# A recurrent and gated-MLP block on eight cores: the first tile opened by halves of its tokens

## The chip, the cores and the metric

The kernel runs on all 8 NeuronCores of one Trainium2 chip. Each core works on its own 4096 tokens, with no communication between cores. The metric is the device time of the slowest core, in microseconds.

## The reference

```python
xn = _layernorm(x, axis=-1)                      # x: (2, 16384, 1024) f32
# s: recurrent branch
u  = einsum('bld,ed->ble', xn, W_in) + b_in
h  = scan over l:  h = exp(lambda_log) * h + gamma * u
s  = einsum('bld,ed->ble', h, W_out) + b_out + xn
# g: gated MLP, int weights / 127
gate, up = xn @ w_gate.T, xn @ w_up.T            # hidden 3072
g  = silu((silu(gate) * up) @ w_down.T)
out = x + s * g
```

## The kernel before

A core's 4096 tokens are 8 tiles of 512; 256 warm-up tokens ahead of them (tile k=0) give the scan its starting state. x is normalised token-wise (tokens on partitions) to `xnb` in f16 and transposed to `xnbT` (features on partitions). Tile k then runs: gate and up projections in 12 groups `g` of 256 hidden units each, the recurrent input projection, the scan, the output projection, the down projection, and a combination with x. From tile 2 on the gate and up matmuls use seven products of half-size blocks in place of eight, and need sums of weight blocks. Tile 1 computes plainly, and while it does, VectorE (`weight_sums(g)`, lines 798 to 805) and GpSimd (`weight_diff(g)`, line 1228) make these sums from the weights that stand in SBUF, and ScalarE's queue stores them (`store_sums`, line 616).

The order on each engine is written out by hand; each engine runs its own program and waits on semaphores. What matters here is the opening, tile k=1:

- SyncE issues x in four pieces of 128 tokens, 512 KB each (line 1109), then the weights of groups 0 to 3, 1 MB each (`load_first`, line 1112, `LEAD = 4`). Each later group's load waits for the sums of the group four before it (`s_sd`), and from group 6 on for a free one of six slots. A group's 1 MB holds four blocks in the order A11, A12, A22, A21.
- ScalarE issues six small transfers (eps, identity, lambda, gamma, the input bias, the mask; lines 693 to 696), waits for eps, loads the table of the square root with a dummy activation (698), and for each piece j takes the root (565) and normalises (580). Then a dummy activation loads the silu table (702), and `tr_evict` copies blocks 0 and 2 of the transposed tile out of PSUM (588). In each group it computes two silus (610) and issues the store of the sums.
- VectorE makes the statistics of piece j (747, 758), and then the reciprocal and the negated mean of piece j - 1 (`rstd`, 765 and 767); after the loop those of piece 3, and `tr_evict`, blocks 1 and 3 (774). Then `weight_sums(g)` and the products of silu and up (965) of each group.
- TensorE waits for the identity, transposes 4 x 8 blocks of 128 x 128 (`transpose_first`, 293) into four PSUM banks, and signals each bank after piece 3. `plain_group(g)` (365) then does four accumulations (gate and up, two halves each) of 8 matmuls over 512 tokens. Groups alternate between banks 0 to 3 and 4 to 7, so group 1 needs the banks of the transposes evicted, and group 2 those of group 0. The warm-up tokens are transposed (305) before group 7; the input projection of tiles 0 and 1 (338) comes before group 8.
- GpSimd issues larger loads that convert types or are needed later: the warm-up x (1301), the output bias (1304), and after `weight_diff(4)` the input weights, f32 to bf16 (`winT`, 1306). `weight_diff(4)` waits for the store of group 0's sums.

## Time and profile before

| | before |
|---|---|
| median of 3 runs | 1165.48 us (1162.33 to 1167.23) |
| profiled execution | 1165.33 us |
| its span on the slowest core (2) | 1163.6 us |
| spans of all cores | 1155.6 to 1163.6 us |
| TensorE busy (matmuls) | 1122.7 us, 96% |
| VectorE, ScalarE, GpSimd busy | 68%, 31%, 57% |
| DMA | 256.09 MB, mean 220 GB/s |

The times in the rows count from the first instruction of the core. PE is TensorE, DVE is VectorE, ACT is ScalarE, POOL is GpSimd, SP is SyncE; a q behind the name is its sequencer, which issues transfers. L365 is line 365 of the kernel. In a timeline a row gives start, length, engine, line, operation, output and inputs, the count of merged instructions, and in brackets the idle time before it and what ended it.

### The profile page before, as it was taken

The page shows a single profiled execution, that of the slowest core. Times are in us where ns is not written, and L with a number is a line of the kernel's source. Part 1 is how long each engine was busy: PE and PEld are TensorE (multiplying, and loading weights), DVE is VectorE, ACT ScalarE, POOL GpSimd, SP SyncE. Part 2 cuts the span into 40 slices and gives each one's busy share as a digit, 9 for nine tenths or more (in the row PEclk, how much of TensorE's full clock was granted, in tenths as well). Part 3 has the DMA queues.
Part 4 walks back from the last instruction along what each step waited for, and adds up shares of the span by engine and source line. Part 5 has one row for each costly group of instructions (what it writes and reads, how often), then busy time and mean ns, then how long its engine had stood idle before and what let it go on. Part 6 is the DMA issues. An engine that isn't in the chain of part 4 may idle for free.

```text
span 1163.6 us, 23086 instructions; the slowest of 8 cores (1155.6 to 1163.6 us)
## 1 busy us (share of the span) xinstructions
PE 1122.7 (96%) x7544; PEld 734.1 (63%) x7544; DVE 788.3 (68%) x1042; ACT 365.3 (31%) x687; POOL 664.4 (57%) x576
## 2 busy tenths in 40 slices
PE   3999999889999999999999999999999999999997
PEld 2454445776448864588546884488744886468843
DVE  4474857788776667766767667766677667776663
ACT  3153033222333323333223333333233331433311
POOL 3261168565076853587464862758535885458736
PEclk9999999999999999999999999999999999999999
DMA  8999960978567886588567785768855786758723
GB/s 246 262 285 251 312 174 11 261 242 264 134 231 219 255 252 200 193 249 254 195 197 235 258 281 145 248 217 256 281 156 198 246 250 220 217 208 256 234 83 127
DMA packets 86933, 256.09 MB, mean 220 GB/s; under 512 B 36384, under 2 KB 36384, under 8 KB 81568
## 3 DMA queue, kind: packets, MB, share of 16 engines
q1 hardware_dynamic: 82128, 231.24, 63.5%
q0 software_dynamic: 2096, 13.89, 5.4%
q10 hardware_dynamic: 2592, 9.48, 2.0%
q8 instruction: 63, 1.03, 0.4%
q14 instruction: 54, 0.44, 0.1%
HBM read 223.39 MB, written 28.31 MB: 216 GB/s over the span
## 4 chain that ended last, share of the span: by engine, by line
PE 85%; DMA 5%; DVE 4%; DVEq 2%; issue 2%; POOLq 1%; ACT 1%; SPq 1%; ACTq 0%
PE pb L385 38%; PE pb L496 18%; PE pb L338 9%; PE pb L365 7%; PE pb L440 6%; PE pb L476 4%; DMA wbuf<-wd_t 3%; PE pb L430 2%; DVE guT L781 1%; DMA xbuf<-xe 1%; DVE u L976 1%; DVEq L854 1%; DMA wbuf<-sums 1%; DVEq L984 1%; POOLq L1293 0%
## 5 line engine op out<-in xcount | busy, mean ns | idle before, releaser
L385 PE MATMUL pb<-tsum,wbuf 128*128 128x256 f16 x2688 | 320.8, 273 | 1.5 <-DMA wbuf<-sums 1.3
L385 PEld LDWEIGHTS pb<-tsum,wbuf 128*128 128x128 f16 x2688 | 261.4, 98 | 34.6 <-issue 2.0
L385 PE MATMUL pb<-xnbT,wbuf 128*128 128x256 f16 x2016 | 250.4, 272 | 10.2 <-DVE u L976 8.2
L385 PEld LDWEIGHTS pb<-xnbT,wbuf 128*128 128x128 f16 x2016 | 195.9, 98 | 39.0 <-issue 15.0
L1292 POOL TENSOR_TENSOR c<-c,s_sb 128x512 bf16<-128x512 bf16 x64 | 95.1, 1486 | 165.5 <-ACT c L690 156.5
L1241 POOL TENSOR_TENSOR wbuf<-wbuf 128x1024 f16<-128x1024 f16 x77 | 163.7, 2126 | 8.4 <-DMA wbuf<-wgb_t 7.0
L1249 POOL TENSOR_TENSOR hbT<-c,silu 128x256 f16<-128x256 f32 x84 | 56.4, 671 | 175.8 <-ACT silu L624 175.8
L624 ACT ACTIVATE silu<-c 128x256 bf16<-128x256 f32 x252 | 104.5, 415 | 138.1 <-DVE c L976 135.0
L976 DVE SCALAR_TENSOR_TENSOR c<-pb,pu 128x512 f32<-128x512 f32 x168 | 116.1, 691 | 19.5 <-PE pb L385 16.6
L781 DVE TENSOR_TENSOR_SCAN guT<-lam_sb,carry,guT 128x512 bf16<-128x512 f32 x64 | 100.2, 1601 | 25.4 <-ACT guT L599 24.9
L496 PE MATMUL pb<-wbuf,hbT 128*128 128x512 f16 x504 | 112.2, 379 | 4.3 <-DMA wbuf<-wd_t 3.5
L976 DVE SCALAR_TENSOR_TENSOR pu<-pb,pu 128x512 f32<-128x512 f32 x84 | 58.0, 690 | 85.4 <-ACT pu L630 81.8
L624 ACT ACTIVATE silu<-pb 128x256 bf16<-128x256 f32 x84 | 32.3, 384 | 221.8 <-PE pb L385 197.1
L1294 POOL TENSOR_TENSOR xbuf<-xbuf,c 128x512 f32<-128x512 f32 x64 | 89.9, 1404 | 9.9 <-issue 1.0
L496 PEld LDWEIGHTS pb<-wbuf,hbT 128*128 128x128 f16 x504 | 49.0, 98 | 64.9 <-issue 6.6
L365 PE MATMUL pb<-xnbT,wdfull 128*128 128x512 f16 x384 | 86.3, 388 | 1.4 <-ACT xnbT L588 1.4
L338 PE MATMUL pb<-xnbT,hbT 128*128 128x512 f16 x384 | 83.9, 379 | 0.0
L496 PE MATMUL pb<-wdfull,hbT 128*128 128x512 f16 x336 | 74.8, 379 | 0.0
L976 DVE SCALAR_TENSOR_TENSOR c<-pb,u 128x512 f32<-128x512 f32 x84 | 58.1, 692 | 20.0 <-issue 16.1
L365 PEld LDWEIGHTS pb<-xnbT,wdfull 128*128 128x128 f16 x384 | 38.2, 100 | 48.7 <-issue 5.6
L976 DVE SCALAR_TENSOR_TENSOR u<-pb,pu 128x512 f32<-128x512 f32 x84 | 58.1, 692 | 14.2 <-issue 12.5
L599 ACT ACTIVATE guT<-pb,bgam_sb,gam_sb 128x512 bf16<-128x512 f32 x64 | 49.8, 777 | 57.0 <-PE pb L338 57.0
(118 smaller groups left out, 1332.0 us busy)
## 6 DMA issues: line engine op xcount, KB each, us to landing
wbuf<-sums SPq DMA_DIRECT2D x84, 768.0 KB, 5.8
wbuf<-wgb_t SPq DMA_DIRECT2D x84, 512.0 KB, 5.6
wbuf<-wd_t SPq DMA_DIRECT2D x21, 1536.0 KB, 10.0
wbuf<-wga_t SPq DMA_DIRECT2D x84, 256.0 KB, 5.2
out<-xbuf SPq DMA_DIRECT2D x31, 512.0 KB, 7.9
wdfull<-wgu_t SPq DMA_DIRECT2D x12, 1024.0 KB, 18.0
xbuf<-xe SPq DMA_DIRECT2D x6, 2048.0 KB, 13.0
sums<-wbuf ACTq DMA_DIRECT2D x12, 768.0 KB, 15.9
```

The lines of the kernel that those rows point to most:

```text
L338: ins = eng.matmul(pb[b0 + ec % 2][:, 0:tw], w[:, at + ec * 128:at + ec * 128 + 128], rhs, start=(kc == 0), stop=(kc == NK - 1))
L365: ins = eng.matmul(bank[i][:, :], w[:, col:col + 128], xnbT[:, kc * T:(kc + 1) * T], start=(kc == 0), stop=(kc == NK - 1))
L385: ins = eng.matmul(bank[:, half * 256:half * 256 + 256], w[:, half * 512 + kc * 128:half * 512 + kc * 128 + 128], rhs(kc), start=(first an ...
L440: ins = eng.matmul(bank[:, 0:512], a(c), b(c), start=(first and c == 0), stop=(c == 3), skip_group_check=True)
L496: ins = eng.matmul(pb[bank + m][:, 0:512], a(c, m), b(c), start=(first and c == 0), stop=(c == 11), skip_group_check=True)
L624: eng.activation(silu[:, col:col + 256], src[:, 0:256], AF.Silu, scale=scale).then_inc(s_a, 1)
L781: eng.tensor_tensor_scan(buf[:, ec * tw:(ec + 1) * tw], lam_sb[:, ec:ec + 1].broadcast_to([128, tw]), buf[:, ec * tw:(ec + 1) * tw], init, ...
L976: eng.scalar_tensor_tensor(dst[:, :], bank[:, :], HSC, u[:, :], ALU.mult, ALU.add).then_inc(s_d, 1)
L1241: eng.tensor_sub(slot(G, S4), slot(G, A12), slot(G, S2)).then_inc(s_s4, 1)
L1249: eng.tensor_mul(h4[:, i, 1, c + 1], c22[:, 256:512], silu[:, 768:1024]).then_inc(s_l, 1)
L1292: eng.tensor_mul(gslab[i % 4][:, 0:w], gslab[i % 4][:, 0:w], s_sb[:, blk])
L1294: eng.tensor_add(xbuf[p][:, blk], xbuf[p][:, blk], gslab[i % 4][:, 0:w]).then_inc(s_comb, 1)
```

## The change

The first tile is opened by halves of its tokens:

- SyncE: x pieces 0 and 1, the identity, the first half of group 0's weights (A11 and A12), x pieces 2 and 3, the second half, then groups 1 to 3 as before.
- VectorE: the reciprocal of piece j directly behind its statistics. The evictions of the first half of the tokens follow the reciprocal of piece 2, those of the second half the reciprocal of piece 3.
- ScalarE: the eps constant is written by GpSimd's memset in place of a transfer. The evictions of the first half of the tokens come between pieces 1 and 2. The silu table and the four remaining small transfers follow the evictions of the second half.
- TensorE (`start_up`): transposes of pieces 0 and 1; banks 0 and 1 of group 0 for the first 256 tokens; transposes of piece 2; banks 2 and 3 for these tokens; transposes of piece 3; all four banks for the other 256 tokens. 64 matmuls of 256 columns stand in place of 32 of 512.
- The sums of group 0 on VectorE and GpSimd wait for both halves of the weights.

```diff
@@ -26,6 +26,7 @@
 HSC = 2.0 ** -14
+EPS = 1e-5
@@ -107,7 +108,6 @@
     ident_h = di("ident", [128, 128], F16)
-    eps_h = di("epsv", [128, 1])
     out_h = nc.dram_tensor("out", [NT * T, D], F32, kind="ExternalOutput").ap()
@@ -182,6 +182,7 @@
     s_eps, s_id, s_set, s_bout = sem("s_eps"), sem("s_id"), sem("s_set"), sem("s_bout")
+    s_w0a = sem("s_w0a")
     s_win, s_wout = sem("s_win"), sem("s_wout")
@@ -208,8 +209,8 @@
-    n_tr = lambda k, q: q + 1 if k == 1 else 5 + q
-    n_tev = lambda k, i: i + 1 if k == 1 else 3
+    n_tr = lambda k, q, h=1: 4 * h + q + 1 if k == 1 else 9 + q
+    n_tev = lambda k, i, h=1: 2 * h + i + 1 if k == 1 else 5
     n_ln = lambda k, j: j + 1 if k == 1 else 5 + j if k == 0 else 4 * k - 1 + j
@@ -285,17 +286,53 @@
+    def tr_dst(q, h):
+        return xnbT[:, q * D:(q + 1) * D].rearrange("p (c t) -> p c t", t=T)[:, :, h * 256:(h + 1) * 256]
+    def tr_src(q, h):
+        return pbh[4 + q][:, :].rearrange("p (c t) -> p c t", t=T)[:, :, h * 256:(h + 1) * 256]
     def tensor_prog(eng):
-        def transpose_first():
-            for j in range(4):
-                eng.wait_ge(s_ln, n_ln(1, j))
-                for kc in range(NK):
-                    ins = eng.transpose(
-                        pbh[4 + kc // 2][:, (kc % 2) * T + j * 128:(kc % 2) * T + (j + 1) * 128],
-                        xnb[:, j * D + kc * 128:j * D + (kc + 1) * 128],
-                        ident_sb[:, :])
-                    if j == 3 and kc % 2 == 1:
-                        ins.then_inc(s_tr, 1)
+        def transpose_first(j):
+            eng.wait_ge(s_ln, n_ln(1, j))
+            for kc in range(NK):
+                ins = eng.transpose(
+                    pbh[4 + kc // 2][:, (kc % 2) * T + j * 128:(kc % 2) * T + (j + 1) * 128],
+                    xnb[:, j * D + kc * 128:j * D + (kc + 1) * 128],
+                    ident_sb[:, :])
+                if j % 2 == 1 and kc % 2 == 1:
+                    ins.then_inc(s_tr, 1)
+        def first_half(i, h):
+            lo, hi = (F_A21, F_A22) if i >= 2 else (F_A11, F_A12)
+            for kc in range(NK):
+                if i == 0 and kc % 2 == 0:
+                    eng.wait_ge(s_tev_v if kc % 4 else s_tev_a, n_tev(1, kc // 4, h))
+                w = first(0, hi if kc >= 4 else lo)
+                col = (i % 2) * 512 + (kc % 4) * 128
+                ins = eng.matmul(
+                    pb[i][:, h * 256:(h + 1) * 256], w[:, col:col + 128],
+                    xnbT[:, kc * T + h * 256:kc * T + (h + 1) * 256],
+                    start=(h == 0 and kc == 0), stop=(kc == NK - 1),
+                    skip_group_check=True)
+            if h == 1:
+                ins.then_inc(s_p, 1)
+        def start_up():
+            eng.wait_ge(s_id, 16)
+            transpose_first(0)
+            transpose_first(1)
+            eng.wait_ge(s_w0a, 16)
+            first_half(0, 0)
+            first_half(1, 0)
+            transpose_first(2)
+            eng.wait_ge(s_w1[0], n_w1(0))
+            first_half(2, 0)
+            first_half(3, 0)
+            transpose_first(3)
+            for i in range(4):
+                first_half(i, 1)
@@ -358,8 +395,6 @@
                 for kc in range(NK):
-                    if g == 0 and i == 0 and kc % 2 == 0:
-                        eng.wait_ge(s_tev_v if kc % 4 else s_tev_a, n_tev(1, kc // 4))
                     w = first(g, hi if kc >= 4 else lo)
@@ -530,8 +565,7 @@
-        eng.wait_ge(s_id, 16)
-        transpose_first()
+        start_up()
         for k in range(1, NT + 1):
@@ -544,7 +578,8 @@
                     project_in(1)
-                plain_group(g)
+                if g:
+                    plain_group(g)
             if k >= KW:
@@ -582,10 +617,10 @@
-        def tr_evict():
+        def tr_evict(h):
             for q in (0, 2):
-                eng.wait_ge(s_tr, n_tr(1, q))
-                eng.copy(xnbT[:, q * D:(q + 1) * D], pbh[q + 4][:, :]).then_inc(s_tev_a, 1)
+                eng.wait_ge(s_tr, n_tr(1, q, h))
+                eng.copy(tr_dst(q, h), tr_src(q, h)).then_inc(s_tev_a, 1)
@@ -690,17 +725,16 @@
-        eng.dma_start(eps_sb[:, :], eps_h[:, :]).then_inc(s_eps, 16)
-        eng.dma_start(ident_sb[:, :], ident_h[:, :]).then_inc(s_id, 16)
+        eng.wait_ge(s_eps, 1)
+        eng.activation(dummy_sb[:, :], eps_sb[:, :], AF.Sqrt)
+        for h in range(2):
+            for j in (2 * h, 2 * h + 1):
+                sqrt(1, j, 1)
+                ln_apply(1, j)
+            tr_evict(h)
+        eng.activation(dummy_sb[:, :], eps_sb[:, :], AF.Silu)
         for src, dst in ((ll_h, ll_sb), (gam_h, gam_sb), (bin_h, bin_sb), (mask_h, mask_sb)):
             eng.dma_start(dst[:, :], src[:, :]).then_inc(s_set, 16)
-        eng.wait_ge(s_eps, 16)
-        eng.activation(dummy_sb[:, :], eps_sb[:, :], AF.Sqrt)
-        for j in range(4):
-            sqrt(1, j, 1)
-            ln_apply(1, j)
-        eng.activation(dummy_sb[:, :], eps_sb[:, :], AF.Silu)
-        tr_evict()
         for k in range(1, NT + 1):
@@ -768,10 +802,10 @@
-        def tr_evict():
+        def tr_evict(h):
             for q in (1, 3):
-                eng.wait_ge(s_tr, n_tr(1, q))
-                eng.tensor_copy(xnbT[:, q * D:(q + 1) * D], pbh[q + 4][:, :]).then_inc(s_tev_v, 1)
+                eng.wait_ge(s_tr, n_tr(1, q, h))
+                eng.tensor_copy(tr_dst(q, h), tr_src(q, h)).then_inc(s_tev_v, 1)
@@ -799,6 +833,8 @@
                 eng.wait_ge(s_st[g % 4], 16 * (g // 4))
+            if g == 0:
+                eng.wait_ge(s_w0a, 16)
             eng.wait_ge(s_w1[g % NFIRST], n_w1(g))
@@ -1019,10 +1055,9 @@
             aggr(1, j, 1)
-            if j:
-                rstd(1, j - 1, 1)
-        rstd(1, 3, 1)
-        tr_evict()
+            rstd(1, j, 1)
+            if j >= 2:
+                tr_evict(j - 2)
         for k in range(1, NT + 1):
@@ -1104,10 +1139,11 @@
-        for j in range(4):
+        def load_rows(j):
             r0 = WARM + j * 128
                           xe[r0:r0 + 128, :]).then_inc(s_x1[j], 16)
         def load_first(g):
@@ -1144,7 +1180,14 @@
-        for g in range(LEAD):
+        load_rows(0)
+        load_rows(1)
+        eng.dma_start(ident_sb[:, :], ident_h[:, :]).then_inc(s_id, 16)
+        eng.dma_start(first(0, F_A11, 2), wgu_t[0:128, 0:2 * SLOT]).then_inc(s_w0a, 16)
+        load_rows(2)
+        load_rows(3)
+        eng.dma_start(first(0, F_A22, 2), wgu_t[0:128, 2 * SLOT:4 * SLOT]).then_inc(s_w1[0], 16)
+        for g in range(1, LEAD):
             load_first(g)
@@ -1224,6 +1267,8 @@
                 eng.wait_ge(s_st[g % 4], 16 * (g // 4))
+            if g == 0:
+                eng.wait_ge(s_w0a, 16)
             eng.wait_ge(s_w1[g % NFIRST], n_w1(g))
@@ -1295,6 +1340,7 @@
+        eng.memset(eps_sb[:, :], EPS).then_inc(s_eps, 1)
         for g in range(NG):
@@ -1393,7 +1439,6 @@
         "ident": np.eye(128, dtype=np.float16),
-        "epsv": np.full((128, 1), 1e-5, dtype=np.float32),
     }
```

## Rows read from the trace of the kernel before

**Rows 1.** spans and granted clock of the cores; two of them.

```profile
core 2: 1163.6 us, clock 0.999
...
core 4: 1162.6 us, clock 0.999
```

**Rows 2.** timeline of TensorE, 0 to 200 us; four of its rows.

```profile
12.73 1.01 PE L293 MATMUL pb<-ident_sb,xnb 128*128 128x128 f16 x8 [12.73 <-ACT xnb L580]
...
21.74 51.44 PE L365 MATMUL pb<-xnbT,wdfull 128*128 128x512 f16 x224 [1.40 <-ACT xnbT L588]
...
73.91 7.07 PE L365 MATMUL pb<-xnbT,wdfull 128*128 128x512 f16 x32
80.82 7.43 PE L338 MATMUL pb<-s_sb,winT 128*128 128x256 f16 x64
```

**Rows 3.** chain of waits, 0 to 34 us: start, length, what.

```profile
2.46 11.31 DMA xbuf<-xe
...
20.49 0.20 ACT dummy_sb L702
20.69 0.91 ACT xnbT L588
```

**Rows 4.** timeline of VectorE, 0 to 60 us.

```profile
7.11 1.29 DVE L747 BATCH_NORM_STATS2 stats<-xbuf 128x6 f32<-128x512 f32 x2 [7.11 <-DMA xbuf<-xe]
...
9.34 1.29 DVE L747 BATCH_NORM_STATS2 stats<-xbuf 128x6 f32<-128x512 f32 x2 [0.66 <-DMA xbuf<-xe]
...
10.82 0.14 DVE L765 RECIPROCAL rstd<-sq 128x1 f32<-128x1 f32 x1
...
11.44 1.29 DVE L747 BATCH_NORM_STATS2 stats<-xbuf 128x6 f32<-128x512 f32 x2 [0.24 <-DMA xbuf<-xe]
...
13.86 1.29 DVE L747 BATCH_NORM_STATS2 stats<-xbuf 128x6 f32<-128x512 f32 x2 [0.56 <-DMA xbuf<-xe]
...
20.02 1.29 DVE L774 COPY xnbT<-pb 128x1024 f16<-128x1024 f16 x2 [2.23 <-PE pb L293]
...
21.98 2.45 DVE L805 TENSOR_TENSOR wbuf<-wbuf,wdfull 128x1024 f16<-128x1024 f16 x1
```

**Rows 5.** timeline of ScalarE, 0 to 60 us.

```profile
2.48 1.66 ACTq L696 DMA_DIRECT2D gam_sb<-gam  x1
...
7.36 1.28 ACT L698 ACT_TABLE_LOAD   x1 [7.36 <-DMA eps_sb<-epsv]
...
8.77 0.29 ACT L565 ACTIVATE sq<-mv,eps_sb 128x1 f32<-128x1 f32 x1
11.35 1.24 ACT L580 ACTIVATE xnb<-xbuf,negmr,rstd 128x1024 f16<-128x1024 f32 x1 [2.28 <-DVE negmr L767]
...
20.60 1.91 ACT L588 COPY xnbT<-pb 128x1024 f16<-128x1024 f16 x2
```

**Rows 6.** line 365's matmuls and weight loads in stretches of 3 us.

```profile
21.74:24.74 3.00, 3.00 (x8) 1.05 (x9) 1.00 0.98 382
...
27.74:30.74 3.00, 3.00 (x16) 1.35 (x15) 1.00 0.99 295
```

**Rows 7.** timeline of VectorE on core 1.

```profile
5.92 1.28 DVE L747 BATCH_NORM_STATS2 stats<-xbuf 128x6 f32<-128x512 f32 x2 [5.92 <-DMA xbuf<-xe]
```

**Rows 8.** DMA view of core 2, 0 to 20 us.

```profile
DMA packets 1753, 4.59 MB, mean 230 GB/s; under 512 B 942, under 2 KB 942, under 8 KB 1454
```

**Rows 9.** timeline of GpSimd: its first work behind four constants.

```profile
17.77 2.12 POOL L1228 TENSOR_TENSOR wbuf<-wdfull 128x1024 f16<-128x1024 f16 x1 [17.07 <-DMA wdfull<-wgu_t]
```

**Rows 10.** DMA view at 49.6 to 50 us: issue, size, us to landing.

```profile
wdfull<-wgu_t SPq DMA_DIRECT2D x1, 1024.0 KB, 21.6
```

**Rows 11.** waits of core 4's TensorE, 60 to 80 us: total, times, longest.

```profile
PE pb L365 <- DMA wdfull<-wgu_t: 1.9, 1, 1.9
```

**Rows 12.** DMA view at 44.1 to 44.6 us, the input weights' issue.

```profile
winT<-win_t POOLq DMA_DIRECT2D x1, 2048.0 KB, 25.6
```

**Rows 13.** all engines by stretches; last two: DMA share, GB/s.

```profile
33.00:36.00 3.00, 3.00 (x16) 1.37 (x14) 1.53 (x3) 0.60 (x1) 0.00 (x0) 1.00 1.03 106
```

## The prediction

> **What bounds the kernel now.** I read the span and clock of each core first: core 2 is the slowest, 1163.6 us, and core 4 has 1162.6, both at a clock of 0.999 [rows 1]. The profiled execution took 1165.33 us, so 1.7 us lie around the span; the median of the runs is 1165.48, practically the same. Then the timeline of TensorE: nothing but transposes before 21.74 us, and from there 224 matmuls without a hole, then the rest of tile 1 [rows 2]. After its first matmul TensorE bounds the kernel, with 96% of the span busy; the start is therefore paid one to one, as long as nothing later waits for a transfer. The chain of waits says what the start consists of [rows 3]: the transfer of x up to 13.8 us, the last quarter's statistics, normalisation and transposes, then a dummy activation of ScalarE (20.49) and its eviction (20.69). In the matmul windows the reader sees the second cost: 8 matmuls of 512 columns in 3 us after 21.74, 16 in 3 us after 27.74 [rows 6]. The pace doubles between them: the lower of the two clock levels (1.2 GHz, 0.427 us for 512 columns) lasts until about 27.7, 6 us after the dense work began (the clock column of this view reads 1.00 all the time, the counts don't). That is 14 matmuls, each 0.21 us longer, 3.0 us. At the full level one takes 0.216: (51.44 - 3.0) / 224. The first group ends at 21.74 + 32 x 0.216 + 3.0 = 31.6 us.
>
> **The change, part by part** (core 2, its own rows).
>
> *Statistics of a quarter finished before the next one begins.* x0 starts VectorE at 7.11 (1.29 us for two passes) and ScalarE's root runs 8.77 to 9.06, but the reciprocal stands behind the statistics of x1 and starts at 10.82 [rows 4, 5]. Now it goes first: 9.15, both small operations to 9.55, normalisation 9.70 to 10.94 (1.24 us) where it began at 11.35 [rows 5]. x1 is there at 9.34, VectorE is free at 9.55: passes to 10.84, aggregate to 11.1, root to 11.5, two small ones to 12.0, normalisation 12.15 to 13.4. Transposes follow 0.14 us later and take 1.01 [rows 2]: 13.5 to 14.5.
>
> *Eps set on the chip.* The table load waited for the eps transfer until 7.36 and the root came at 8.77, some 0.1 us after VectorE's aggregate [rows 4, 5]. Its gain is 0 to 0.1 us now. Its worth is that no later x would be held up by it if x came earlier. The memset goes to a GpSimd that is idle until 17.77 [rows 9], so it costs nothing.
>
> *First evictions.* ScalarE evicts blocks 0 and 2 of the first half. A whole block took about 0.95 us (1.91 for two [rows 5]); for a half the bounds are 0.5 and 0.95, and I take 0.55, since a copy scales with its elements: 13.9 to 15.0. VectorE's blocks 1 and 3 stand behind the third quarter's reciprocal, in its program order. That quarter now follows 512 KB of weights, so it takes the slot of the present x3: start at 13.86 instead of 11.44 [rows 4]. Passes to 15.15, aggregate to 15.45, root to 15.85 (ScalarE is free at 15.0), two small ones to 16.3, then two evictions; whole ones took 0.65 (1.29 for two [rows 4]), a half costs 0.35 to 0.65, I take 0.4: 16.4 to 17.2. **So TensorE's dense work starts at 16.9, not at 14.6 when its first two operands are there**: behind the waiting first half stand all its later transposes, so nothing fills this hole.
>
> *Matmuls by halves.* 64 of 256 columns instead of 32 of 512. The extra weight loads are hidden: 64 matmuls of 256 columns with their own load each took 7.4 us in a later stage, 0.115 us each, where half of 0.216 would be 0.108 [rows 2]; bounds 0 to 0.4 us, I take 0.1. First halves of banks 0 and 1 from 16.9 at the lower clock, 14 x 0.213 = 3.0, to 19.9; transposes of quarter 2 (normalised by 17.7) to 20.9; banks 2 and 3, whose weights land at about 17.8, where the whole 1 MB does now (17.77 [rows 9]): 16 more. The clock rose 6 us after the dense start in the present kernel, and one event gives no spread; I take 5, between 3.5 and 6, because 16 transposes and the first matmuls now run shortly ahead of it. With the rise at 21.9 these end at 23.1. x3 lands at about 16.1, VectorE is free at 17.2, so its normalisation is done by 21.0; transposes to 23.6. Then a hole until ScalarE's copy of block 0 (0.6 us) is done: 24.2. Block 2 comes at 24.8, a wait of 0.1. The 32 second halves take 3.5: the group ends at 27.8. **31.6 - 27.8 = 3.8 us gained**, 3.3 to 4.5 by the clock (half a microsecond for each one at the lower level).
>
> *Silu table behind the evictions.* The load and dummy (1.28 + 0.20) delayed block 0 from about 19.9 to 20.6 [rows 5]; that 0.7 us is within the 3.8. In its new place it stands before the first silu, with four transfers issued behind it, 0.4 us each and up to 1.66 when the queue pushes back [rows 5]. ScalarE is busy to 24.8 + 1.5 + 1.8 = 28.1 (up to 32), while the first bank is done at 24.9. Who waits: VectorE's first product, then its sums for group 1. TensorE needs these banks again only at group 2, at 27.8 + 6.9 = 34.7. Nothing, but only because of that cover.
>
> *VectorE's sums of group 0* stand behind the second evictions, 24.8 to about 28 instead of 21.2 to 24.4 [rows 4]. SyncE's fifth weight load waits for them, 28 instead of 24.4, and with it what stands behind it on that queue. Group 4 uses it at 27.8 + 3 x 6.9 = 48.5, so nothing by itself (see the last rival).
>
> *Small constants off the front.* Of 1753 packets in the first 20 us 942 are under 512 B [rows 8]; ScalarE's fourth issue took 1.66 us [rows 5]. Core 1, with the same work, has x0 at 5.92, core 2 at 7.11 [rows 4, 7]. How much of this is the small packets can't be read from the trace. Bounds: x0 0.4 us later (the identity now stands in x's own queue, between x1 and the weights, for x2 and x3) to 1.2 us earlier, core 1's present lead. I take 0.6 us earlier for everything above. The Trainium skill, "DMA: Bandwidth & Descriptors", section "Issuing engines are not separate DMA queues", states that transfers share the 16 engines and interleave whichever engine issued them; by that the whole list of small ones competes with x, and the sum would be the upper end, 3.8 + 1.2 = 5.0 us, in place of 4.4. The packet counts agree with the interleaving, not yet with its price.
>
> **Sum.** 3.8 + 0.6 = 4.4 us, if the later waits keep their place. The one that might not: **weight 7**. On core 2 it is issued at about 49.7 and needs 21.6 us [rows 10], landing at 71.3; TensorE reaches group 7 at 73.9 [rows 2]. On core 4 TensorE already waits 1.9 us there [rows 11]. It shares the engines with the cast transfer of the input weights (25.6 us [rows 12]). Its issue waits for VectorE's sums of group 3, which follow TensorE, so it moves up by the same 3.8 and keeps its distance; I put nothing for it. 1165.3 - 4.4 = **1160.9 us**.
>
> **Rivals.**
> - *Weight 7 caps it.* The shared stretch ends when the input weights' transfer ends, whose start hangs on store 0, and store 0 on sums and silu of group 0, both no earlier than now. If weight 7 lands when it does now, core 2 gains 2.6, core 4 nothing, and core 4's span sets the time: 1162.6 + 1.7 = 1164.3. For it: core 4's wait. Against: its issue moves up, and it then starts ahead of the cast transfer. 0.15.
> - *The transfers speed up by more.* With the list of constants gone the even cores get x as early as core 1, and the pieces follow more closely; the start moves by 1.2 to 2 instead of 0.6 until ScalarE's own chain binds. 1165.3 - 3.8 - 1.8 = 1159.7, and 1159.0 if the clock is lucky too; I put 1159.4. 0.15.
> - *The clock stays low.* If the hole before the second halves and the transposes in between keep TensorE at 1.2 GHz until 25, it rises at about 29.5. Then the first halves end at 24.3, transposes 25.3, the hole 25.9, 17 half matmuls slow and 15 fast: 31.1. Gain 0.5 + 0.6, time 1164.2. Against: from 16.9 to 23 there is no hole in my schedule, and on core 2 a dense start brought the rise in 6 us [rows 6]. The skill's "TensorE: Matmul & The Clock Gate", Part 1, says that the throttled state is the default and activity releases it, which leaves both outcomes open. 0.10.
> - *Slower.* SyncE's queue of weights slides: the fifth load is issued 3.5 to 4 us later, and if each later one and with them weight 7 land 4 us later, core 4 starts group 7 4 us after its present 75.1: 1162.6 + 4 + 1.7 = 1168.3. It decides from the point where weight 7 is over 1 us later on core 4 or 2.6 on core 2. For it: the engines' share is full even at 33 to 36 us, where only 106 GB/s move [rows 13], so that stretch is no sure reserve for the fifth load. Against: the issues from the sixth on follow TensorE's own progress and move up with it. 0.05.
> - My forecast: 0.55.
>
> **How the numbers follow.** The forecast's own spread is 1.5 us by the bounds above, and the runs of the same kernel lie within 1162.3 to 1167.2, so a median can be off by 1.5 more. The range that leaves out two in ten is 1157.5 to 1164.9; it takes in both caps at 1164.2 and 1164.3, and the faster rival. 0.5% is 5.8 us, about what a measurement of this kernel tells from no change; faster than 1159.6 are half of the faster rival (0.08) and a fifth of the forecast (0.12): 0.20. Slower by over 0.5% would need 1171.3, beyond even the slower rival: 0.03 for it and what I overlook. Within: 0.77.
>
> **What would show it.** Right: the first half matmul near 14 to 14.6, a hole, dense from 16 to 17; group 1 starting at about 27 to 28; the first silu after 27 with no wait of TensorE at group 2; no or the same wait for weight 7; all later stages shifted by 4. Wrong: dense matmuls not before 19 (x2 later than 13.9), 256-column matmuls at 0.21 us beyond 24, or TensorE waiting at group 7 on the slowest core.

## The result, and the profile after

| | before | after |
|---|---|---|
| median of 24 runs each | 1165.42 us | 1163.24 us |
| ratio after / before, 95% interval | | 0.9976 [0.9967, 0.9985] |
| profiled execution | 1165.33 us | 1163.97 us |
| its span on the slowest core | 1163.6 us (core 2) | 1162.0 us (core 6) |
| TensorE busy (matmuls) | 1122.7 us, 96% | 1124.0 us, 97% |

The change gains 0.24%, 2.8 us by the ratio. The forecast, 1160.9 us, was a gain of 4.4; what came lies within the range and within half a per cent of no change. The kernel ran again, unchanged, as the first and the last of the experiments below, with ratios of 0.9988 and 0.9997. The three values put the gain between 0.3 and 2.8 us, and the intervals of the two repeats reach to no gain at all. Ratios and means over runs leave out executions in which the clock of a die was disturbed; the first profile of the changed kernel fell into such a one, so the profiled execution in the table and all rows of after are from the first of the two repeats (e1_after).

In the opening the forecast was, if anything, too modest. The timeline of TensorE, core 2, after, as [rows 2] (start, length, what, the count, and in brackets the idle time before and what ended it):

```profile
10.33 1.01 PE L299 MATMUL pb<-ident_sb,xnb 128*128 128x128 f16 x8 [10.33 <-ACT xnb L615]
...
13.92 0.58 PE L314 MATMUL pb<-xnbT,wdfull 128*128 128x256 f16 x2 [0.18 <-ACT xnbT L623]
15.61 3.15 PE L314 MATMUL pb<-xnbT,wdfull 128*128 128x256 f16 x14 [1.10 <-DVE xnbT L808]
...
19.40 2.73 PE L314 MATMUL pb<-xnbT,wdfull 128*128 128x256 f16 x16
...
23.07 3.70 PE L314 MATMUL pb<-xnbT,wdfull 128*128 128x256 f16 x32 [0.49 <-ACT xnbT L623]
26.61 41.60 PE L400 MATMUL pb<-xnbT,wdfull 128*128 128x512 f16 x192
...
68.94 7.07 PE L400 MATMUL pb<-xnbT,wdfull 128*128 128x512 f16 x32
```

Group 1 starts at 26.61 instead of 31.6, and group 7 at 68.94 instead of 73.91 [rows 2]: 5.0 us gained and kept, without a wait for weight 7. Over the eight cores the gain is 4.7 (group 1 at a mean of 30.7 before, 26.0 after), and it is still 4.7 when the groups of tile 2 begin (198.2 and 193.5). Then half of it goes. The same timeline where tile 2's first group begins, before and, below it, after:

```profile
198.69 1.04 PE L385 MATMUL pb<-xnbT,wbuf 128*128 128x256 f16 x8
199.56 2.78 PE L385 MATMUL pb<-tsum,wbuf 128*128 128x256 f16 x24
...
204.63 1.03 PE L385 MATMUL pb<-xnbT,wbuf 128*128 128x256 f16 x8 [1.41 <-DVE u L976]
...
207.29 2.78 PE L385 MATMUL pb<-tsum,wbuf 128*128 128x256 f16 x24
```

```profile
193.72 1.04 PE L420 MATMUL pb<-xnbT,wbuf 128*128 128x256 f16 x8
...
197.21 1.04 PE L420 MATMUL pb<-xnbT,wbuf 128*128 128x256 f16 x8
201.25 1.19 PE L420 MATMUL pb<-xnbT,wbuf 128*128 128x256 f16 x8 [3.00 <-DVE u L1012]
202.23 1.92 PE L420 MATMUL pb<-tsum,wbuf 128*128 128x256 f16 x8
203.94 1.75 PE L420 MATMUL pb<-xnbT,wbuf 128*128 128x256 f16 x8
205.53 2.78 PE L420 MATMUL pb<-tsum,wbuf 128*128 128x256 f16 x24
```

TensorE arrives 4.97 us earlier, waits 1.59 longer for VectorE's first combination `u`, and runs the next 24 matmuls in 4.28 us (201.25 to 205.53) where before took 2.66. Of 4.97 us of lead 1.76 are left. The time from tile 2's first group to tile 3's is 151.5 us on the mean of the cores, before 149.2: 2.3 of 4.7 given back.

There is a second place. The last tile but one, tile 7, takes 137.6 us instead of 136.5, because TensorE waits 1.5 us for VectorE in the down projection, on each of the eight cores; before, the waits of this tile come to 0.5 on the mean. Before and, below it, after, core 2:

```profile
1015.16 5.34 PE L496 MATMUL pb<-wbuf,hbT 128*128 128x512 f16 x24 [0.83 <-DVE c L916]
```

```profile
1011.62 5.34 PE L531 MATMUL pb<-wbuf,hbT 128*128 128x512 f16 x24 [1.52 <-DVE u L952]
```

At the end of the span the cores are 2.9 us ahead on the mean of these two executions. That flatters the change: the eight spans of this execution of before have a mean of 1160.4 us, where the runs of the same kernel beside the experiments have 1158.3 to 1159.3. Compared on one chip, over all runs, the changed kernel's cores are 1.7 us (e1_after) and 0.8 us (h4_after_again) ahead on the mean.

Why the wait in tile 2 grew stands in the timelines of VectorE, SyncE and GpSimd, core 2; first before:

```profile
150.06 6.45 SPq L1103 DMA_TRANSPOSE xnbT<-xnb  x4
...
158.50 2.13 POOL L1221 TENSOR_TENSOR xnb<-xnb,boutb 128x1024 f16<-128x1024 f16 x1 [1.25 <-DMA xnbT<-xnb]
...
198.23 1.89 POOL L1294 TENSOR_TENSOR xbuf<-xbuf,c 128x512 f32<-128x512 f32 x1
...
187.74 1.28 DVE L781 TENSOR_TENSOR_SCAN guT<-lam_sb,carry,guT 128x512 bf16<-128x512 f32 x1 [5.71 <-ACT guT L599]
189.47 12.91 DVE L781 TENSOR_TENSOR_SCAN guT<-lam_sb,carry,guT 128x512 bf16<-128x512 f32 x7 [0.44 <-ACT guT L599]
202.47 0.17 DVE L795 CAST carry<-guT 128x8 f32<-128x8 bf16 x1
202.94 0.69 DVE L976 SCALAR_TENSOR_TENSOR pu<-pb,pu 128x512 f32<-128x512 f32 x1 [0.30 <-issue]
```

The same rows of after:

```profile
145.09 7.43 SPq L1138 DMA_TRANSPOSE xnbT<-xnb  x4
...
156.12 2.12 POOL L1264 TENSOR_TENSOR xnb<-xnb,boutb 128x1024 f16<-128x1024 f16 x1 [3.85 <-DMA xnbT<-xnb]
...
197.35 1.88 POOL L1339 TENSOR_TENSOR xbuf<-xbuf,c 128x512 f32<-128x512 f32 x1
...
182.77 1.32 DVE L815 TENSOR_TENSOR_SCAN guT<-lam_sb,carry,guT 128x512 bf16<-128x512 f32 x1 [3.12 <-ACT guT L634]
184.50 13.79 DVE L815 TENSOR_TENSOR_SCAN guT<-lam_sb,carry,guT 128x512 bf16<-128x512 f32 x7 [0.41 <-ACT guT L634]
198.38 0.88 DVE L829 CAST carry<-guT 128x8 f32<-128x8 bf16 x1
199.56 0.69 DVE L1012 SCALAR_TENSOR_TENSOR pu<-pb,pu 128x512 f32<-128x512 f32 x1 [0.30 <-issue]
```

Read them by how far each moved. The scans follow TensorE's input projection: 4.97 us earlier. The first transpose of tile 2 is issued 4.97 earlier too, but the weights of tile 2's first groups stand ahead of it in SyncE's queue, and GpSimd, which waits for the transposes, starts only 2.4 earlier (156.12 for 158.50). Its chain (residual of tile 2, combination of tile 1) then runs some 43 us almost without a pause and ends 0.9 earlier (199.23 for 200.12). So the chain falls behind VectorE's scans, by 2.6 us at its start and 4.1 at its end, and lies beside all of them, where before the last scan ran free of it. Seven scans take 13.79 instead of 12.91, and the little cast behind them 0.88 instead of 0.17: together the 1.59 us by which the wait grew.

### The profile page after: what moved, and what is told of

Its sections match the earlier page's. It is cut to its first block, busy times and chain, and to the rows that moved or that the text cites. A ratio compares the mean times of both kernels' runs of the same rounds, so it can differ in the third digit from the quotient of the medians.

```text
span 1179.6 us, 23166 instructions; the slowest of 8 cores (1152.8 to 1179.6 us)
## 1 busy us (share of the span) xinstructions
PE 1149.2 (97%) x7576; PEld 750.1 (64%) x7576; DVE 780.8 (66%) x1044; ACT 364.9 (31%) x689; POOL 666.8 (57%) x577
## 4 chain that ended last, share of the span: by engine, by line
PE 85%; DMA 6%; DVE 3%; issue 1%; DVEq 1%; POOLq 1%; ACT 1%; SPq 1%; ACTq 0%
PE pb L420 42%; PE pb L531 17%; PE pb L375 9%; PE pb L475 6%; PE pb L400 4%; PE pb L511 4%; PE pb L465 3%; DMA wdfull<-wgu_t 2%; DMA wbuf<-wd_t 2%; DVE guT L815 1%; DMA wbuf<-sums 1%; DMA xbuf<-xe 1%; PE pb L314 1%; POOLq L1338 0%; POOLq L1341 0%
## 5 line engine op out<-in xcount | busy, mean ns | idle before, releaser
L420 PE MATMUL pb<-tsum,wbuf 128*128 128x256 f16 x2688 | 330.8, 278 | 0.7 <-DMA wbuf<-sums 0.7
L420 PEld LDWEIGHTS pb<-tsum,wbuf 128*128 128x128 f16 x2688 | 267.2, 100 | 37.1 <-issue 1.0
L420 PE MATMUL pb<-xnbT,wbuf 128*128 128x256 f16 x2016 | 255.4, 277 | 5.3 <-DVE u L1012 3.3
L420 PEld LDWEIGHTS pb<-xnbT,wbuf 128*128 128x128 f16 x2016 | 199.9, 99 | 34.6 <-issue 7.4
L815 DVE TENSOR_TENSOR_SCAN guT<-lam_sb,carry,guT 128x512 bf16<-128x512 f32 x64 | 101.9, 1632 | 26.5 <-ACT guT L634 26.1
L531 PE MATMUL pb<-wbuf,hbT 128*128 128x512 f16 x504 | 115.6, 387 | 2.6 <-DVE u L952 1.5
L375 PE MATMUL pb<-xnbT,hbT 128*128 128x512 f16 x384 | 86.9, 389 | 0.0
L400 PE MATMUL pb<-xnbT,wdfull 128*128 128x512 f16 x352 | 76.6, 379 | 1.1 <-DMA wdfull<-wgu_t 1.1
L375 PEld LDWEIGHTS pb<-xnbT,hbT 128*128 128x128 bf16 x384 | 38.2, 100 | 47.6 <-issue 9.8
```

The source lines that it names most:

```text
L375: ins = eng.matmul(pb[b0 + ec % 2][:, 0:tw], w[:, at + ec * 128:at + ec * 128 + 128], rhs, start=(kc == 0), stop=(kc == NK - 1))
L400: ins = eng.matmul(bank[i][:, :], w[:, col:col + 128], xnbT[:, kc * T:(kc + 1) * T], start=(kc == 0), stop=(kc == NK - 1))
L420: ins = eng.matmul(bank[:, half * 256:half * 256 + 256], w[:, half * 512 + kc * 128:half * 512 + kc * 128 + 128], rhs(kc), start=(first an ...
L531: ins = eng.matmul(pb[bank + m][:, 0:512], a(c, m), b(c), start=(first and c == 0), stop=(c == 11), skip_group_check=True)
L815: eng.tensor_tensor_scan(buf[:, ec * tw:(ec + 1) * tw], lam_sb[:, ec:ec + 1].broadcast_to([128, tw]), buf[:, ec * tw:(ec + 1) * tw], init, ...
```

## The experiments

Theory A: this slide costs what tile 2 gives back, through slower scans, a longer wait and the clock behind it. Rival B: the groups of tile 2 wait for their weight loads, which don't move up. Rival C: the profiled difference is chance. The runs come in three groups of four, each on a chip of its own (e1 to e4; e5, e6, f1, f2; h1 to h4), and ratio and gain compare with the kernel before on the same chip. In the table all but the last two columns are means over the eight cores of one profiled execution: start of group 1, the last transposed block of tile 2 landed, mean duration of one of tile 2's scans, TensorE's waits for `u` in tile 2's first group, and the lengths of tiles 2 and 7 (first group to the next tile's first group). The gain is in the mean of the eight cores' spans over all runs, in us. It is steadier than the ratio, which goes by the slowest core: two standard errors are 0.5 to 0.9 us.

| | group 1 | landed | scan | wait | tile 2 | tile 7 | gain | ratio, interval |
|---|---|---|---|---|---|---|---|---|
| before | 30.7 | 157.5 | 1.83 | 1.2 | 149.2 | 136.5 | | |
| e1_after, unchanged | 26.0 | 155.5 | 1.99 | 3.1 | 151.5 | 137.6 | 1.7 | 0.9988 [0.9974, 1.0002] |
| e2_xfirst | 25.5 | 152.9 | 1.86 | 1.7 | 149.6 | 137.4 | 3.7 | 0.9958 [0.9942, 0.9975] |
| e3_rdve | 25.8 | 154.1 | 1.34 | 0 | 148.9 | 137.7 | 3.9 | 0.9968 [0.9954, 0.9981] |
| e4_fill | 25.4 | 154.7 | 1.97 | 0.6 | 150.8 | 137.4 | -4.6 | 1.0044 [1.0027, 1.0061] |
| e5_before_rdve | 31.1 | 157.8 | 1.34 | 0 | 147.7 | 136.2 | 0.5 | 1.0000 [0.9984, 1.0015] |
| e6_both | 26.1 | 153.9 | 1.34 | 0 | 148.2 | 137.7 | 3.6 | 0.9973 [0.9960, 0.9985] |
| f1_const_front | 26.4 | 155.8 | 1.97 | 2.8 | 151.8 | 137.4 | 0.1 | 1.0000 [0.9985, 1.0015] |
| f2_before_order | 28.5 | 155.1 | 1.83 | 1.0 | 149.1 | 136.1 | 2.3 | 0.9979 [0.9965, 0.9993] |
| h1_fill512 | 25.4 | 155.1 | 1.95 | 0.5 | 150.2 | 137.4 | -0.8 | 1.0008 [0.9998, 1.0018] |
| h2_order_xfirst | 28.7 | 155.4 | 1.87 | 1.4 | 149.3 | 136.0 | 1.4 | 0.9980 [0.9971, 0.9990] |
| h3_xfirst_again | 25.9 | 153.0 | 1.86 | 1.7 | 149.5 | 137.5 | 3.6 | 0.9964 [0.9952, 0.9977] |
| h4_after_again, unchanged | 25.8 | 154.4 | 1.95 | 2.5 | 151.2 | 137.5 | 0.8 | 0.9997 [0.9984, 1.0010] |

(In the column of waits those under 0.7 us are left out.)

**The unchanged kernel again** (e1_after, h4_after_again).

> The changed kernel itself, beside which the others of this chip stand. Theory A (the opening gains about 5 us, tile 2's opening gives half of it back): ratio to before 0.997 to 0.999, TensorE reaches the seven-product groups of tile 2 at 193 to 194 us against 197 to 200 before, and then waits 2 to 4 us for VectorE's first products, against 1 to 1.7 before; on some cores the clock then reads 0.5 for a few microseconds near 201. Rival B (the gain is lost in tile 1 at the weight loads): arrival at tile 2 no earlier than 196.

> The changed kernel itself, as the mark for the others of this chip: ratio 0.9975 to 0.999.

Both repeat the pattern: tile 2 at 151.5 and 151.2. C falls. In e1 the lower clock shows near 201 us on seven of eight cores, in h4 on six. The ratio of h4, 0.9997, misses what was expected of it (0.9975 to 0.999).

**Transposes of tile 2 ahead of its weights** (e2_xfirst, h3_xfirst_again).

```diff
-            if g == (2 if k == 2 else 0):
+            if g == 0:
                 for j in range(4):
                     transpose(k, j)
```

> The transposes of tile 2 are issued ahead of the weight loads of its groups 0 and 1 instead of behind them. Theory A says that the loads hold the transposes back, these start GpSimd's chain of residuals and combinations of some 43 us, and that chain slows VectorE's scans from 1.25 to 2.11 us each: transposes landing 3 to 5 us earlier, chain over before the last three scans, TensorE's wait at the first group of tile 2 down from about 3 to about 1 us, time 1.5 to 2.5 us below the changed kernel. Rival C (scans slow for another reason, or the wait hangs on TensorE's own progress): no change, within 0.5 us. Rival D: the loads now come later and tile 2's first groups wait for them: slower by 1 us or more.

> The changed kernel with the transposes first once more, on the same chip as the changed kernel itself: 1.5 to 2.5 us below it if the earlier ratio of 0.9958 against 0.9988 holds; within 1 us if that was chance.

The timeline of core 2 in e2_xfirst, SyncE, GpSimd's first step and its last, VectorE:

```profile
143.63 7.11 SPq L1138 DMA_TRANSPOSE xnbT<-xnb  x4
...
152.74 2.12 POOL L1264 TENSOR_TENSOR xnb<-xnb,boutb 128x1024 f16<-128x1024 f16 x1 [1.94 <-DMA xnbT<-xnb]
...
192.31 1.89 POOL L1339 TENSOR_TENSOR xbuf<-xbuf,c 128x512 f32<-128x512 f32 x1
...
196.55 0.17 DVE L829 CAST carry<-guT 128x8 f32<-128x8 bf16 x1
```

GpSimd starts 3.4 us earlier than in e1 and is through before the last scan begins (expected was before the last three); the cast is back at 0.17. Tile 2 is shorter by 1.9 us (149.6), the lower clock shows near 201 on two cores instead of seven, and the ratio falls from 0.9988 to 0.9958. The repeat on another chip: tile 2 shorter by 1.7, 0.9997 to 0.9964, no core with the lower clock near 201. By the slowest core that is 3.5 and 3.8 us, more than the 1.5 to 2.5 expected; by the mean of the cores it is 2.0 and 2.8, nearer to what tile 2 shows. The weights now come later in the queue, and tile 2 doesn't suffer, which speaks against B.

**Residual of tile 2 on VectorE** (e3_rdve), four steps off GpSimd's chain, done by VectorE before the scans; the same on the kernel before (e5_before_rdve).

```diff
 # VectorE, tile 1
                 for i in range(4):
                     token_sum(2, i)
+                residual(2)
 # GpSimd
                 combine(k, b)
-                if k == 1 and i < 4:
-                    residual(2, i)
```

> Tile 2's four residual additions move from GpSimd to VectorE, between its token sums and its weight sums, where VectorE is idle later on. GpSimd's chain gets shorter by 2.1 + 2.3 + 5.0 + 2.1 = 11.5 us of which most should end before the scans. Theory A: scans at 1.25 us but for the first ones, the first wait of TensorE in tile 2 at 0 to 1 us, no drop of the clock near 201, time 2 to 4 us below the changed kernel. Rival C (the scans aren't slowed by GpSimd): scans still at 2.1 us, no change or slower by VectorE's 2.7 us of extra work.

> The kernel before with tile 2's four residual additions on VectorE. Theory A (the change arrives 4.7 us earlier at a bound that stands still, GpSimd's chain; what the change loses there is new): before, TensorE waits only 1 to 1.7 us there, so the gain is about 1 us, ratio 0.998 to 1.000, and the length of tile 2 falls by 1 us, against 2.6 in the changed kernel. Rival (the move helps either kernel alike, by 2 to 3 us): ratio 0.9975 or below.

e3's timeline of core 2:

```profile
190.00 1.28 DVE L815 TENSOR_TENSOR_SCAN guT<-lam_sb,carry,guT 128x512 bf16<-128x512 f32 x1 [0.44 <-ACT guT L634]
192.08 2.66 DVE L815 TENSOR_TENSOR_SCAN guT<-lam_sb,carry,guT 128x512 bf16<-128x512 f32 x2 [0.79 <-ACT guT L634]
194.82 0.17 DVE L829 CAST carry<-guT 128x8 f32<-128x8 bf16 x1
195.29 0.69 DVE L1012 SCALAR_TENSOR_TENSOR pu<-pb,pu 128x512 f32<-128x512 f32 x1 [0.30 <-PE pb L420]
```

```profile
195.80 2.22 PE L420 MATMUL pb<-xnbT,wbuf 128*128 128x256 f16 x16
```

With GpSimd out of the way a scan takes 1.28 us, VectorE idles before each for ScalarE, and TensorE runs on where it waited 3.0 us. Tile 2 takes 148.9. A's chain is thus shown from both ends: GpSimd earlier, or GpSimd shorter. On the kernel before the same edit also shortens tile 2, by 1.5 us in the trace, yet the measured time is the same (1.0000). Half of the 1.5 goes again in tile 3 (137.1 us, before 136.3), and the rest is within the interval, which reaches down to 0.9984.

**Both** (e6_both).

> The changed kernel with both edits: transposes of tile 2 ahead of the weight loads, its residual additions on VectorE. Each alone gave back tile 2's 2.3 us. Theory A: they remove the same wait, so together no more than 0.5 us below the better one: ratio to before 0.9955 to 0.997. If they add up, 0.994.

Tile 2 at 148.2 is the shortest of the changed kernels, but the time, 0.9973, is just above the range expected of a shared wait (0.9955 to 0.997), and the gain on the mean, 3.6, is that of either edit alone. The two mend one wait and don't add up. The slowest core of the profiled execution, core 5, is held up elsewhere, by a weight load of tile 1:

```profile
72.47 7.79 PE L400 MATMUL pb<-xnbT,wdfull 128*128 128x512 f16 x29 [4.04 <-DMA wdfull<-wgu_t]
```

**Filling TensorE's wait** (e4_fill, h1_fill512): matmuls into a bank that the group then overwrites, 20 of 256 columns or 10 of 512.

```diff
+            if G == NG:
+                for _ in range(20):
+                    eng.matmul(pb[7][:, 0:256], slot(G, A22)[:, 0:128], b11(0),
+                               start=True, stop=True, skip_group_check=True)
             eng.wait_ge(s_d, n_d(G, D_U4))
```

> 20 matmuls of 256 columns that nothing reads (2.2 us at the full clock) are put where TensorE waits in tile 2's first group, so that the wait is filled and VectorE's lateness stays. Theory E (most of what is given back is the clock, which falls behind the longer hole): no clock of 0.5 near 201, mean clock 0.998 to 0.999 on all cores, time 1 to 2 us below the changed kernel. Theory A without E (the hole itself costs): equal to the changed kernel, or slower by up to 0.5 us where the hole is shorter than the filling.

> The changed kernel with TensorE's first wait in tile 2 filled again, now by 10 matmuls of 512 columns (the same 2.2 us, half the instructions of the run that filled it with 20 of 256). If the clock that falls behind the hole is part of the loss, there is again no 0.5 near 201 us. The 20-matmul run lost 2 to 3 us per tile in tiles 3 and 4 by waits for VectorE; if that hung on the number of instructions, tile 3 onwards is now as in the changed kernel (137.0 and 136.1 us for the next two tiles) and the time 0.5 to 1.5 us below it; if it comes of where the engines stand to each other after the filling, it stays at 138 to 139 and the time is 3 to 6 us above it.

The timeline of TensorE, core 2, h1_fill512:

```profile
197.16 2.32 PE L451 MATMUL pb<-xnbT,wbuf 128*128 128x512 f16 x10
199.89 1.03 PE L420 MATMUL pb<-xnbT,wbuf 128*128 128x256 f16 x8 [0.41 <-DVE u L1016]
200.81 1.03 PE L420 MATMUL pb<-tsum,wbuf 128*128 128x256 f16 x8
...
202.55 2.78 PE L420 MATMUL pb<-tsum,wbuf 128*128 128x256 f16 x24
```

The 24 matmuls behind the wait take 2.66 us again, though VectorE is as late as ever (without the filling TensorE would have stood from 197.16 to 199.89): so the lower clock in e1 came with TensorE's idle stretch. No core of e4 or h1 has it near 201; three of e4 and two of h1 have it near 220, behind later waits. Tile 2 gains 1.0 us against h4 (150.2). But both kernels are slower than the changed one, on the mean of the cores by 6.3 (e4) and 1.6 us (h1). In e4 tiles 3 to 6 take 138.1, 139.1, 137.3 and 137.5 us, in e1 137.0, 136.1, 136.0 and 136.2. In h1 they take 136.5, 136.1, 137.4 and 137.6, in h4 136.9, 136.3, 136.0 and 136.3: with half the instructions the loss comes two tiles later and is smaller. TensorE's waits on core 6 between 300 and 1150 us (total, times, longest), e4 and then e1:

```profile
PE pb L535 <- DVE u L956: 6.0, 4, 2.3
```

```profile
PE pb L531 <- DVE u L952: 3.7, 3, 1.5
```

TensorE waits later, at the down projection, for VectorE. Why some 2.3 us of filling near 197 us brings that on is open; the expectation of a gain missed in both.

**Small constants back ahead of x** (f1_const_front): ScalarE's four small transfers before its first table load, the rest as after.

```diff
+        for src, dst in ((ll_h, ll_sb), (gam_h, gam_sb), (bin_h, bin_sb), (mask_h, mask_sb)):
+            eng.dma_start(dst[:, :], src[:, :]).then_inc(s_set, 16)
         eng.wait_ge(s_eps, 1)
...
-        for src, dst in ((ll_h, ll_sb), (gam_h, gam_sb), (bin_h, bin_sb), (mask_h, mask_sb)):
-            eng.dma_start(dst[:, :], src[:, :]).then_inc(s_set, 16)
```

> The changed kernel with the four small transfers (lambda, gamma, input bias, mask) issued by ScalarE at the start again; eps stays a memset and the identity stays in SyncE's queue. If small packets slow x: x piece 0 lands 0.4 to 1 us later, group 1 starts 0.6 to 1.5 us later than in the changed kernel. If they cost nothing (core 1's start speaks for that): both within 0.3 us.

The DMA view of core 2, 0 to 20 us, f1 and then e1:

```profile
DMA packets 1776, 4.64 MB, mean 232 GB/s; under 512 B 831, under 2 KB 831, under 8 KB 1599
```

```profile
DMA packets 1241, 4.96 MB, mean 248 GB/s; under 512 B 256, under 2 KB 256, under 8 KB 1024
```

575 small packets more, and on the mean of the cores x lands 0.2 (x0) to 0.5 us (x1) later, outside what the other eight traced executions of this opening show (x0 5.3 to 5.5 us, here 5.7; x1 7.3 to 7.5, here 7.9). Group 1 begins at 26.4, where those have 25.4 to 26.1: 0.3 to 1.0 later, 0.4 against e1, at the low end of what was expected (0.6 to 1.5). So the price of these four is small. The identity and eps, which before also had ahead of x, are not in it.

**The order alone, without halves** (f2_before_order): the kernel before, with the reciprocal directly behind its own statistics, eps by memset, the identity behind x1, silu table and small transfers behind the evictions. With the transposes first as well: h2_order_xfirst.

```diff
 # VectorE
-            if j:
-                rstd(1, j - 1, 1)
-        rstd(1, 3, 1)
+            rstd(1, j, 1)
 # ScalarE
-        eng.activation(dummy_sb[:, :], eps_sb[:, :], AF.Silu)
         tr_evict()
+        eng.activation(dummy_sb[:, :], eps_sb[:, :], AF.Silu)
```

> The kernel before with only: each reciprocal behind its own statistics, eps by memset, identity behind x piece 1, the silu table and the small transfers behind the evictions. No halves, no weights between the pieces. By the working of the prediction the last piece decides: piece 3 lands at 12.5 to 13.5, normalised 2 us sooner than before since ScalarE is not held up by the earlier ones, and 0.7 us from the table: group 1 starts at 27 to 29 us, so 2 to 3.5 of the 4.7 us come without the halves. Rival (the halves carry the gain): group 1 starts at 30 or later. The time is then 0.5 to 2 us below before, with the same loss in tile 2 in proportion.

> The order-only opening (reciprocals in place, eps by memset, small transfers late, no halves) with the transposes of tile 2 ahead of its weight loads. The order-only kernel gains 2.2 us at group 1 and loses nothing in tile 2. Theory A (a bound that stands still at GpSimd's chain, moved up by earlier transposes): transposes land 2 us earlier still, tile 2 is 0.5 to 1.5 us shorter than its 149.1, ratio 0.996 to 0.9975. If the order-only kernel isn't near the bound: unchanged at 0.998.

Group 1 starts at 28.5: 2.2 us of the opening's 4.7 come from the order, 2.5 from the halves, give or take the half microsecond by which single executions of one opening differ. With this smaller lead the wait in tile 2 stays at 1.0 (before 1.2) and no core's clock falls near 201; the time, 0.9979, is as good as the whole change's. With the transposes first nothing more is gained (0.9980); on the changed kernel the same edit gives 0.3%. But here the edit doesn't bring the transposes in earlier (155.4, without it 155.1; 2 us earlier was expected), so h2 is no test of A. What fits A is f2: the transposes land earlier by the whole lead, and nothing is given back. The loss in tile 2 begins somewhere between a lead of 2.1 us (arrival at 196.1) and one of 4.7.

The table shows one thing that A doesn't cover. Tile 7 takes 137.4 to 137.7 us in every kernel with the halves, whatever was done to tile 2, and 136.0 to 136.5 in the four without them. No experiment asked why.

**The best version** is the changed kernel with tile 2's transposes ahead of its weights: 0.9958 and 0.9964 of before on two chips, where the changed kernel had 0.9988 and 0.9997. It beats both. Of the opening's 4.7 us it keeps 3.6 to 3.7 on the mean of the cores.

## Why the prediction was right, and where it wasn't

**The opening, term by term** (core 2; forecast times with the 0.6 us of the constants taken off). First half matmul 14.0: 13.92. x2 13.26: 12.63, better than x3's slot. The evictions are the size taken, 0.38 each on VectorE (forecast 0.4) and 0.54 on ScalarE (0.55):

```profile
12.63 1.29 DVE L781 BATCH_NORM_STATS2 stats<-xbuf 128x6 f32<-128x512 f32 x2 [1.44 <-DMA xbuf<-xe]
...
15.04 0.76 DVE L808 COPY xnbT<-pb 128x512 f16<-128x512 f16 x2
```

```profile
13.19 1.07 ACT L623 COPY xnbT<-pb 128x512 f16<-128x512 f16 x2 [0.61 <-PE pb L299]
...
26.36 1.09 ACT L645 ACTIVATE silu<-pb 128x512 bf16<-128x512 f32 x2 [1.43 <-PE pb L314]
```

The hole behind the first two matmuls came where it was put, for VectorE's copy queued behind x2's reciprocal: dense work from 15.61, forecast 16.3. The clock: the 16 matmuls from 19.40 took 2.57 us; with 0.213 at the lower and 0.11 at the full level 8 of them were slow, so it rose near 21.1, 5.5 us after the dense start (forecast 5). The 32 second halves took 3.54 (3.5). Group 1 at 26.61, forecast 27.2. x3 was far off, landing at 13.7 us (forecast 16.1 less 0.6), but its transposes stand behind TensorE's own matmuls, so this moved nothing. What came earlier than forecast and counted is x2 (next but one).

**Silu table and sums behind the evictions:** nothing, as forecast. The first silu runs at 26.36, a little before the 27 that the signs named, and the 192 matmuls from 26.61 have no hole.

**Small constants off the front:** the term of the opening that was too small. Over the eight cores x0 landed at 6.5 us before and at 5.4 after, 1.1 earlier, and x2 0.8 earlier than the x3 whose slot it took (12.9 and 12.1); I had put 0.6. The four late ones account for 0.2 to 0.5 of it (f1); what eps and the identity have in the rest was not separated. The Trainium skill, "DMA: Bandwidth & Descriptors", "Issuing engines are not separate DMA queues", has the whole list interleave with x. f1 agrees in kind: four transfers on ScalarE's queue delay x on SyncE's by 0.2 to 0.5 us. The sum by that rule, a gain of 5.0, was met on core 2 (5.0); the mean over the cores, 4.7, lies midway between it and my 4.4.

**Weight 7:** right in this execution. TensorE waits 0.5 us for it on core 4, where it waited 1.9 [rows 11], and 0.7 on core 6. In others single cores waited for a weight load between 61 and 73 us, by 2.3 to 4.0 us (core 4 in e2, 1 and 5 in e6, 0 in h1), and in each of these three executions the slowest core was among them. So the term may have cost the slowest core of some executions; no run here isolates it. Neither the sliding queue nor the low clock in the opening came about. The faster rival, earlier transfers, was right about x and wrong about the total, since it too let all later waits keep their place.

**The step that failed** is the sum's condition, "if the later waits keep their place", with its sign "all later stages shifted by 4". Only weight 7 was looked at. Everything in tile 1 shifted by 4.7, but one chain, whose start hangs on transposes queued behind weight loads, shifted by 2.0 on the mean (2.4 on core 2), and its neighbour on VectorE by 4.5 (4.97). That gave back 2.3 us of 4.7 in the traces. The row for it was in the profile before: a 1.41 us wait for `u`, behind a VectorE that was busy from 187.74 to 202.64 with hardly a pause, so any slowing of it went straight to TensorE. Taking 2.3 from the 4.7 leaves 2.4; tile 7, longer by 1.1 us, takes it to 1.3, which is about what the repeats show (1.7 and 0.8 on the mean of the cores, 1.4 and 0.3 by the slowest). The two traces end 2.9 apart because tiles 3 to 6 take 545.3 us together after and 546.9 before; the three other kernels without the halves have 545.2 to 546.3 there, so little of these 1.6 is the change's. Why tile 7 waits stays open, and so does why the first measurement showed as much as 2.8.

That the result lies in the range is owed to the range's width, drawn for other rivals, and to the first measurement coming out high: 0.9997 of 1165.3 would be 1165.0, just outside.

## What to carry to other kernels

A gain at the front is only carried through if everything that meets later moves by the same amount: list the chains that start from a transfer or a queue, ask by how much each moves, and look where one that moved less comes to lie beside one that moved more. The places to look are those where the bounding engine already waits a little for an engine that is busy right up to that wait. And put a transfer that starts a long chain ahead of bulk loads that nobody needs yet.

## What the runs showed of the hardware

- A scan of 512 elements on VectorE takes 1.28 us alone and on the mean 1.97 (13.79 / 7) beside GpSimd's tensor operations; a cast of 8 elements went from 0.17 to 0.88. GpSimd slows too: its steps take 1.8 to 1.9 us beside the scans (1.89 at 198.23 before) and 1.15 alone (185.34 and 186.64 before). The Trainium skill, "SBUF — State Buffer", "Who interferes with whom", states that the two engines share a pair of ports as an exclusive lock, and that whoever doesn't hold it is blocked fully. The cast agrees: it ended at 199.26, with GpSimd's step (199.23). The scans are slowed beside steps that follow one another almost without a gap, not stopped for the whole of them; how the lock passes between the two, these rows don't show.
- TensorE's granted clock fell in the middle of dense work, behind one wait. The stretches of core 2, 4 us each, after (PE, PEld, DVE, ACT, POOL busy, granted clock, DMA share, GB/s); below them the same of e3, without the wait:

```profile
196.00:200.00 4.00, 2.25 (x21) 1.76 (x18) 3.61 (x4) 0.38 (x1) 3.09 (x2) 1.00 0.33 98
200.00:204.00 4.00, 2.75 (x17) 2.08 (x18) 2.66 (x5) 0.83 (x2) 1.27 (x2) 0.75 0.38 158
204.00:208.00 4.00, 4.00 (x32) 3.33 (x31) 3.37 (x5) 1.01 (x2) 3.10 (x3) 0.82 0.41 118
```

```profile
200.00:204.00 4.00, 3.39 (x32) 2.84 (x30) 3.52 (x5) 1.12 (x3) 2.85 (x3) 1.00 0.90 272
```

It spent part of 200 to 208 us at 1.2 GHz, and the 24 matmuls there cost 1.6 us more than at the full level. So a wait of 3.0 us cost 4.6. Filling it kept the clock up there (h1_fill512) and still didn't pay.
